# FFN on one core: the next tile's rows transposed one block at a time inside the last block of the gate and up products

## What was changed

Inside block 10 a transposed block follows each group, in the ring of four banks, so the ring's order has four more places per tile. ScalarE writes the first high part in block 10 and the other three ahead of the last SiLU; VectorE writes low part `g-1` behind the sums of group `g` (for `g = 1` behind the reciprocal and two normalizations too), and the last one behind the block. In tile 0 the inverse transforms 1, 2 and 3 all follow block 9, where 2 and 3 followed block 10. The last tile has no transposes.

```diff
-IFFT_AFTER = {8: [0], 9: [1], 10: [2, 3]}
+IFFT_AFTER = {8: [0], 9: [1, 2, 3]}
...
@@ c_names (the order of the steps on each engine)
-        if j >= 2:
-            pe.append(f"dn{j - 2}")
+            pe += [f"dn{j - 2}"] if j >= 2 and g == KT - 1 else []
+            if j == NI - 1:
+                pe.append(f"tr{g}")
+                dve += [f"rlo{g - 1}"] if g else []
...
-            act += [f"silu{j - 1}"] + (["y0", "y1"] if j == 1 else []) + [f"hi{j - 1}"]
+            act += [f"silu{j - 1}"] + (["y0", "y1"] if j == 1 else []) + (["rhi0"] if j == NI - 1 else []) + [f"hi{j - 1}"]
...
-    pe += [f"tr{k}" for k in range(KT)]
-    act += [f"silu{NI - 1}"] + [f"rhi{k}" for k in range(KT)] + [f"hi{NI - 1}"]
+    act += [f"rhi{k}" for k in range(1, KT)] + [f"silu{NI - 1}", f"hi{NI - 1}"]
     pool += [f"mul{NI - 1}", f"lo{NI - 1}"]
-    dve += [f"rlo{k}" for k in range(KT)] + ["norm2", "norm3"]
+    dve += [f"rlo{KT - 1}", "norm2", "norm3"]
@@ c_ring
             order += [("gate", j, g), ("up", j, g)]
+            if j == NI - 1:
+                order.append(("tr", g))
@@ ScalarE
-            def after_gate(t, j, first):
+            def operand_hi(t, k):
+                act.wait_ge(pe_c, PC.at(t, f"tr{k}"))
+                nc.scalar.activation(rhs[:, 0, k], ps[:, bank[True]["tr", k]], ACT.Copy).then_inc(act_c, AC.step(f"rhi{k}"))
+
+            def after_gate(t, j, first, last=False):
+                if j == NI and not last:
+                    for k in range(1, KT):
+                        operand_hi(t, k)
                 if j:
                     silu(t, j - 1, first)
+                if j == NI - 1 and not last:
+                    operand_hi(t, 0)
@@ VectorE
+            def operand_lo(t, k):
+                dve.wait_ge(act_c, AC.at(t, f"rhi{k}"))
+                tt(rhs[:, 1, k], ps[:, bank[True]["tr", k]], rhs[:, 0, k].bitcast(F32), ALU.subtract
+                   ).then_inc(dve_c, VC.step(f"rlo{k}"))
+
-            def ffn(t, first):
+            def ffn(t, first, last=False):
...
                             norm_factors(t)
                             layer_norm(t, 0)
                             layer_norm(t, 1)
+                        if j == NI - 1 and not last:
+                            operand_lo(t, g - 1)
...
-                next_from_ring(t)
+                operand_lo(t, KT - 1)
                 layer_norm(t, 2)
                 layer_norm(t, 3)
@@ TensorE, left and bank_free
+                if name == "tr":
+                    return dve_c, VC.at(t, f"rlo{j}")
...
                 if n >= 4:
-                    pe.wait_ge(*left(t, ring[first][n - 4]))
+                    before = ring[first][n - 4]
+                    if last and before[0] == "tr":
+                        before = ring[first][n - 8]
+                    pe.wait_ge(*left(t, before))
                 elif not first:
-                    pe.wait_ge(dve_c, VC.at(t - 1, f"rlo{n}"))
+                    pe.wait_ge(*left(t - 1, ring[first][n - 4]))
@@ TensorE, ffn
+                        if j == NI - 1 and not last:
+                            if g == 0:
+                                pe.wait_ge(ld_stage, t * 16 + 16 * (2 * NT + 2))
+                            bank_free(t, ("tr", g), first)
+                            transpose(g, bank[True]["tr", g], pe_c, PC)
...
-                for k in () if last else range(KT):
-                    if k == 0:
-                        pe.wait_ge(ld_stage, t * 16 + 16 * (2 * NT + 2))
-                    pe.wait_ge(*left(t, ring[first][k - 4]))
-                    transpose(k, NBANK // 2 + k, pe_c, PC)
```

More of the change, by code:

```diff
@@ L919, in after_gate, with ffn @@
                                          ).then_inc(act_c, AC.step("std"))
-            def ffn(t, first, start):
+            def ffn(t, first, start, last=False):
                 for j in range(start, NI + 1):
@@ L925, in ffn @@
                         before_gate(t, j, first)
-                    after_gate(t, j, first)
+                    after_gate(t, j, first, last)
             def ffn_head(t, end):
@@ L933, in ffn_head @@
                         after_gate(t, j, False)
-            def next_from_ring(t, first):
-                transposed_hi(lambda k: NBANK // 2 + k, pe_c, lambda n: PC.at(t, n), AC, act_c)
-                hidden_hi(t, NI - 1, first)
             act.wait_ge(gu_scaled, 1)
@@ L943, in _ @@
             ffn(0, True, 0)
-            next_from_ring(0, True)
+            hidden_hi(0, NI - 1, True)
             extra(NT, ACT_C_END, True)
@@ L948, in _ @@
                 ffn(t, False, TURN)
-                next_from_ring(t, False)
+                hidden_hi(t, NI - 1, False)
                 ffn_head(t + 1, TURN)
-            ffn(NT - 1, False, TURN)
+            ffn(NT - 1, False, TURN, True)
             hidden_hi(NT - 1, NI - 1, False)
@@ L1344, in ffn @@
                         layer(t, j)
-            def next_from_ring(t):
-                transposed_lo(lambda k: NBANK // 2 + k, act_c, lambda n: AC.at(t, n), VC, dve_c)
             dve.wait_ge(gu_scaled, 1)
             ffn(0, True)
-            next_from_ring(0)
+            operand_lo(0, KT - 1)
             dve.wait_ge(dve_c, VC.at(0, "rlo3"))
@@ L1356, in _ @@
                 ffn(t, False)
-                next_from_ring(t)
+                operand_lo(t, KT - 1)
                 layer_norm(t, 2)
                 layer_norm(t, 3)
-            ffn(NT - 1, False)
+            ffn(NT - 1, False, True)
             layer_norm(NT - 1, 2)
@@ L1542, in left, with bank_free @@
                 return dve_c, VC.at(t, f"{name}{j}_{step[2]}")
-            def bank_free(t, step, first):
+            def bank_free(t, step, first, last=False):
                 n = ring[first].index(step)
                 if n >= 4:
-                    pe.wait_ge(*left(t, ring[first][n - 4]))
+                    before = ring[first][n - 4]
+                    if last and before[0] == "tr":
+                        before = ring[first][n - 8]
+                    pe.wait_ge(*left(t, before))
                 elif not first:
-                    pe.wait_ge(dve_c, VC.at(t - 1, f"rlo{n}"))
+                    pe.wait_ge(*left(t - 1, ring[first][n - 4]))
                 elif n < 2:
@@ L1554, in bank_free, with partial @@
                     pe.wait_ge(dve_b, VB.at(NT - 1, f"rlo{n}"))
-            def partial(t, j, g, first):
+            def partial(t, j, g, first, last):
                 for i, name in enumerate(("gate", "up")):
@@ L1560, in partial @@
                         pe.wait_ge(prep_gu, j + 1)
-                    bank_free(t, (name, j, g), first)
+                    bank_free(t, (name, j, g), first, last)
                     if j == 0 and i == 0:
@@ L1585, in ffn @@
                     for g in range(KT):
-                        partial(t, j, g, first)
+                        partial(t, j, g, first, last)
                         if 2 <= j < stop:
                             mm = down(t, j - 2, g, first)
+                            if g == KT - 1:
+                                mm.then_inc(pe_c, PC.step(f"dn{j - 2}"))
                         elif j < 2 and not first:
                             down(t - 1, NI - 2 + j, g, False).then_inc(pe_c, PC.step(f"prev{j}_{g}"))
-                    if 2 <= j < stop:
-                        mm.then_inc(pe_c, PC.step(f"dn{j - 2}"))
+                        if j == NI - 1 and not last:
[3 more added lines that the diff above has]
+                            transpose(g, bank[True]["tr", g], pe_c, PC)
                     if first and j in IFFT_AFTER:
```

## The computation

```python
x = _layernorm(x + attn(x))
w_gu = dequant_fp4(gate_up)            # scale per group of 128 inputs
gate_up = einsum('bsh,oh->bso', x, w_gu)
gate, up = gate_up[..., :1408], gate_up[..., 1408:]
h = silu(gate) * up
y = einsum('bsi,hi->bsh', h, w_down)
x = _layernorm(x + y / rms(y))
```

## Where the time went without the edit

| | |
|---|---|
| median of 3 runs | 992.99 us (992.72 to 993.39) |
| profiled execution | 991.36 us, span 989.6 us, granted clock 0.994 |
| busy share of the span | PE 96%, DVE 69%, ACT 42%, POOL 29% |
| tile 1, block 10: first gate matmul starts | 815.04 us |
| tile 1, block 10: group 1's first matmul, its sum on VectorE | 816.63 us, 817.37 us |
| tile 1, last down matmul of block 10 starts | 821.16 us |
| tile 2, first gate matmul starts | 824.96 us |
| ends of tiles 0, 1, 2: first product behind the transposes | 749.38, 824.96, 899.55 us |

### Its profile

The page is one execution under the profiler, slowest core; times in us unless marked ns, Lnnn a source line. Parts: engine busy times, 40 slices in busy tenths (PEclk is TensorE's granted clock), DMA queues, the critical chain, the costliest instruction groups (busy, mean ns, idle before and its releaser), DMA issues.

```text
span 989.6 us, 12977 instructions
## 1 busy us (share of the span) xinstructions
PE 945.6 (96%) x4320; PEld 778.8 (79%) x4320; DVE 682.4 (69%) x1085; ACT 411.5 (42%) x682; POOL 287.6 (29%) x227
## 2 busy tenths in 40 slices
PE   4899999999999999999999998999999999999994
PEld 4888887887888888888888886787877877877873
DVE  6867989888876642323322489986677697697695
ACT  3622333323244434323422442435435545545545
POOL 5500000000002103600540078436942343443442
PEclk9999999999999999999999999999999999999998
DMA  6202122132217511200120232231113003002002
GB/s 259 67 20 107 64 94 103 58 149 106 85 64 275 193 64 43 77 10 22 68 81 0 89 104 62 87 106 43 43 44 128 0 2 127 0 0 85 1 1 86
DMA packets 26157, 74.60 MB, mean 75 GB/s; under 512 B 2816, under 2 KB 2944, under 8 KB 24960
## 3 DMA queue, kind: packets, MB, share of 16 engines
q1 hardware_dynamic: 21504, 57.26, 16.1%
q0 software_dynamic: 4608, 16.78, 4.6%
HBM read 53.06 MB, written 20.97 MB: 75 GB/s over the span
## 4 chain that ended last, share of the span: by engine, by line
PE 79%; DVE 11%; POOL 4%; issue 3%; ACT 2%; DMA 1%; ACTq 0%; SPq 0%; DVEq 0%; POOLq 0%
PE ps L1411 22%; PE ps L1413 21%; PE ps L1412 21%; PE ps L1567 7%; PE ps L1568 7%; DVE praw L1226 2%; DVE praw L1228 2%; POOL wrk L546 2%; DVE praw L1223 1%; DVE hid L1261 1%; DVE praw L1294 1%; POOL arena L656 1%; POOL act_h L652 1%; DMA ev<-wT_d 1%; POOL arena L552 1%
## 5 line engine op out<-in xcount | busy, mean ns | idle before, releaser
L1411 PE MATMUL ps<-rhs,arena 128*128 128x512 f32 x576 | 224.7, 390 | 0.9 <-DVE rhs L1151 0.9
L1294 DVE SCALAR_TENSOR_TENSOR praw<-ps,gus,praw 128x512 f32<-128x512 f32 x264 | 183.2, 745 | 60.7 <-PE ps L1568 57.4
L1412 PE MATMUL ps<-rhs,arena 128*128 128x512 f32 x576 | 224.3, 389 | 0.0
L1413 PE MATMUL ps<-rhs,arena 128*128 128x512 f32 x576 | 224.2, 389 | 0.0
L1261 DVE TENSOR_TENSOR hid<-act_h,hid 128x512 fp32r<-128x512 f32 x64 | 57.4, 897 | 168.9 <-ACT hid L811 168.9
L1567 PE MATMUL ps<-rhs,arena 128*128 128x512 f32 x352 | 139.2, 395 | 3.0 <-DVE rhs L1255 2.5
L1568 PE MATMUL ps<-rhs,arena 128*128 128x512 f32 x352 | 137.2, 390 | 0.0
L1411 PEld LDWEIGHTS ps<-rhs,arena 128*128 128x128 f32 x576 | 108.1, 188 | 24.1 <-DVE rhs L1151 1.7
L1413 PEld LDWEIGHTS ps<-rhs,arena 128*128 128x128 f32 x576 | 108.2, 188 | 22.8
L1412 PEld LDWEIGHTS ps<-rhs,arena 128*128 128x128 f32 x576 | 108.2, 188 | 22.0
L731 ACT ACTIVATE ev<-ps 128x512 f32<-128x512 f32 x96 | 57.1, 597 | 149.1 <-PE ps L1413 127.6
(11 more groups left out here) (174 smaller groups left out, 1470.6 us busy)
## 6 DMA issues: line engine op xcount, KB each, us to landing
praw<-w_d POOLq DMA_DIRECT2D x18, 512.0 KB, 4.7
wrk<-w_d POOLq DMA_DIRECT2D x14, 512.0 KB, 4.5
ev<-wT_d SPq DMA_DIRECT2D x4, 1024.0 KB, 6.4
stage<-xT_d SPq DMA_DIRECT2D x4, 1024.0 KB, 4.8
spill_t<-wrk SPq DMA_DIRECT2D x8, 512.0 KB, 3.1
spill_g<-ev SPq DMA_DIRECT2D x8, 512.0 KB, 3.4
spill_u<-wrk SPq DMA_DIRECT2D x8, 512.0 KB, 2.6
stage<-spill_t SPq DMA_DIRECT2D x4, 1024.0 KB, 5.5
```

The lines of the kernel that those rows point to most:

```text
L1294: stt(acc(j, i), ps[:, bank[first][name, j, g]], gus[:, 2 * j + i, g:g + 1], acc(j, i), ALU.mult, ALU.add).then_inc(dve_c, VC.step(f"{name ...
L1411: nc.tensor.matmul(o, w_h, x_h, start=first, stop=False)
L1412: nc.tensor.matmul(o, w_h, x_l, start=False, stop=False)
L1413: return nc.tensor.matmul(o, w_l, x_h, start=False, stop=last)
```

## On the chip

Slower: a run takes 0.97% more time than it did.

| | before | after |
|---|---|---|
| median | 993.07 us (992.72 to 993.39, 4 runs) | 1002.95 us (1001.25 to 1003.14, 4 runs) |
| ratio | | 1.0097, 95% interval 1.0084 to 1.011 |
| profiled execution | 991.36 us, span 989.6 us | 1001.25 us, span 999.4 us |
| busy TensorE, VectorE | 945.6, 682.4 us | 946.1, 683.7 us |

A forecast was written before the change was run, and what follows sets the result against it. TensorE was taken to bound the kernel, busy almost without a break. Losses of 6.8 us at the ends of tiles 1 and 2 plus 3 us at tile 0's end made about 9 to 10 us: 1001.5 us, range 997 to 1005.

The forecast's parts named there:

- What the change could save: At three tile ends, some 1.7 us of TensorE's wait around the transposes is removable: at most 5 us.
- The ends of tiles 1 and 2: VectorE's chain to low part 0, then 2.94 us per group, starts the next tile 2.8 us later at each end.
- The term that was mis-sized: ScalarE's last SiLU behind four high parts delays the next tile's first partial sums: another 0.6 us or so per end.
- Tile 0's end: Chain behind three inverse transforms about 1.2 us; ScalarE's table load and square roots delay tile 1's third gate product some 2 us.
- The last tile: It has no transposes and changes by nothing.
- The sum: All tile ends together: 6.8 + 3, about 9 to 10 us slower; 90% chance of slower by over 0.2%.

## Review

### Why the prediction was right

**The main cause.** The kernel became 9.9 us slower (1002.95 us against 993.07) because TensorE waits for PSUM banks that hold transposed blocks until VectorE has written their low parts; at tile 0's end it also waits for ScalarE's first partial sum. Before the change all transposes stood behind the block, and nothing in the block needed their banks. Now gate product 2 of the last block needs the bank of transposed block 0, product 3 that of block 1, the next tile's first product that of block 2. At tile 1's end those waits are 2.50, 0.59 and 0.67 us, at tile 2's 2.50, 0.58 and 0.59. With the bank released by ScalarE's high part instead (the kernel then leaves out the low part of the operand in tiles 1 to 3), VectorE's instructions and order the same, the kernel took 997.10 us, and each of these tile ends took 2.3 us less. That shows the hold, and excludes that the block simply has more work than VectorE can do.

**What the change could save: right, and small.** The prediction set the removable wait at 1.7 us per tile end. After the change a group of four transposes cost little on TensorE (the next product started 0.35 us behind the first of them, 820.50 to 820.85 us). Product 2 could have started at 822.57 + 0.35 = 822.92 and started at 825.66; counted in the same way the three delays are 2.7, 0.9 and 0.9 us, 4.5 in all. From the block's first product to the next tile it took 12.68 us, so without the delays it would be 8.2, against 9.92 before: the old wait of 1.7 us did go, and was outweighed. With only tile 0's inverse transforms moved and the transposes left together, tile 1 started 1.2 us earlier, though that came back within the tile (993.37 us in all, against 993.14).

**The ends of tiles 1 and 2: right.** The prediction had a chain on VectorE (two sums, reciprocal, two normalizations, low part 0) and then a loop of 2.94 us per group, with the next tile 12.9 us behind the block's first product, 2.8 us later than before. Measured: loops of 2.92 and 3.01 us, 12.68 us, and 2.76 and 2.92 us lost. Within a loop the errors cancel: the sums start 0.86 us behind the product (0.74 predicted), the low part 1.32 us behind the sums (1.41), and the next product 0.74 us behind the low part (0.79). With the two normalizations moved ahead of the sums, where VectorE had idled 2.2 us, the first wait fell from 2.50 to 0.95 us and the kernel took 1000.35 us. So about 1.6 us of each of these ends is the place of the normalizations; the rest is the loop itself.

**The term that was mis-sized.** The prediction added 0.6 us to each of these ends, since ScalarE's last SiLU stands behind all four high parts and would release the first partial sum late. No such wait is in the trace: the copy started at 834.17 us, and the product that needs its bank followed the one before it at 834.89. It was just in time, because the products themselves were late: with the banks released by the high parts the same product waited 1.25 us for that copy. So the two delays run side by side, and the prediction added them; 0.6 us at each of two ends is 1.2 us too much. The same mechanism does hold where more stands behind it: at tile 0's end, with a table load (1.28 us) and four square roots (0.85 us) in between, the wait was 1.91 us, and putting the SiLU ahead of the last high part cut it to 0.70 us.

**Tile 0's end: right.** Predicted 1.2 us until tile 1 starts and some 2 us behind that, for ScalarE's table load and square roots ahead of the first partial sum; measured 0.93 and 2.43 us. VectorE's work for an inverse transform took 1.7 us, where the prediction had 1.6. The Trainium skill, page "ScalarE: Activation LUTs", section "What ACT_TABLE_LOAD costs", gives 1283 ns for a load and 1380 ns more for a drain. The trace agrees with the load (1.28 us) and shows no such drain around it: the instruction ahead ended at 753.40 us, the load started at 753.42, the square roots at 754.72. The prediction's term of 1.28 us alone was the one that fits.

**The last tile: right in the sum, not in the reason.** The prediction said that nothing changes there. In fact the ring's order now has the fourth up product wait for the sum of gate product 2, behind the normalizations:

```profile
977.95 2.72 DVE L1302 SCALAR_TENSOR_TENSOR praw<-ps,gus,praw 128x512 f32<-128x512 f32 x4
...
978.75 0.50 PE L1584 MATMUL ps<-rhs,arena 128*128 128x512 f32 x1 [1.25 <-DVE praw L1302]
...
985.59 0.50 PE L1423 MATMUL ps<-arena 128*128 128x512 f32 x1 [0.65 <-POOL arena L659]
```

Before the change TensorE waited twice at the end for the hidden values' low part from GpSimd instead:

```profile
971.46 0.50 PE L1411 MATMUL ps<-arena 128*128 128x512 f32 x1 [0.83 <-POOL arena L656]
...
975.68 0.50 PE L1411 MATMUL ps<-arena 128*128 128x512 f32 x1 [1.21 <-POOL arena L656]
```

The new wait of 1.25 us took the place of 0.83 + 1.21 - 0.65 = 1.39 us of these, and from tile 3's first product to the end it took 90.30 us against 90.05.

**The sum: close, in part by luck.** The terms add up to 9.8 us, which would be 1002.8; the prediction named 1001.5 without saying why it went lower. Of the 9.8 us between the two profiled executions, 5.7 are at the ends of tiles 1 and 2 (6.8 predicted), 3.4 at tile 0's end (3.2), 0.25 in the last tile (nothing predicted) and 0.5 stand ahead of all changed code. So scatter and two small terms made up for the 1.2 us that didn't come.

**What remains.** With the bank freed early the kernel was still 4.0 us above the one before: 2.5 us at tile 0's end (70.74 against 68.20 us from the transforms to a common point in tile 1) and 0.7 us at each later end (75.26 against 74.59). Of the 2.5 us, 0.8 go to a stretch at half clock, which neither the kernel before nor the changed one had there in its profile. Behind the rest its trace shows waits for ScalarE's first partial sum (2.84 us at tile 0's end, 1.25 and 1.16 us at the others). At the later ends some 0.4 us of them may come from this kernel itself: GpSimd's product in the SiLU's chain took 1.70 us there, beside low parts that read SBUF, and 1.29 after the change. A kernel with that wait removed as well was not run, so that it is all of the rest is argued and not shown.

### What to carry to other kernels

Moving work into a gap is only free if its result leaves its buffer as fast as the ring turns: count from the write of the bank to its last reader, with all that stands ahead of that reader in its engine's order, and compare it with the ring's period. Here the hidden transposes saved 1.7 us per end and made three delays of 4.5 us in all. If such a step is put in, what isn't urgent (here two normalizations) goes into the reader's idle time ahead of it, which won 1.6 us per end, and a long chain of another engine (here the SiLU) goes ahead of a copy, which cut one wait from 1.91 to 0.70 us. Neither alone was enough (1000.35 and 1001.81 us against 993.14 before), and both together were not run.

### What the runs showed of the hardware

Two normalizations on VectorE took 1.79 us at tile 1's end after the change (823.22 us), while GpSimd multiplied from 823.01 to 824.27 us, and 1.00 us with the normalizations moved ahead, where GpSimd was idle. The Trainium skill, page "SBUF — State Buffer", section "Who interferes with whom", says that an instruction of this kind on VectorE can take a port pair that it shares with GpSimd, so that one blocks the other for a whole instruction; the two durations agree with it.

TensorE's granted clock fell to half, 1.2 GHz, for a few us behind some of the long waits. With the normalizations moved ahead it fell right behind the wait of 1.90 us at tile 0's end. The columns are the stretch, its length, busy time of PE, its weight loads, DVE, ACT and POOL, the granted clock, DMA share and GB/s:

```profile
761.00:763.00 2.00, 2.00 (x6) 1.57 (x5) 2.00 (x4) 0.00 (x0) 0.00 (x0) 0.50 0.73 272
```

Matmuls of 512 columns then started 0.43 us apart and not 0.225. From the third gate product of tile 1 to the wait for GpSimd it took 803.88 - 759.19 = 44.69 us there, and 800.06 - 756.20 = 43.86 us after the change, 0.8 us more without a new wait. From tile 0's end on, the profiled executions show four such drops: this one, one behind the wait of 2.84 us in the kernel with the bank freed early, and two behind waits of 2.50 and 2.52 us in the kernel with the last SiLU ahead. Each began within 1 us of the end of its wait. The changed kernel's profile has waits of 1.91 and 2.50 us in the same places and no drop, so such a wait doesn't always bring one; its three other runs had a mean clock of 0.989 to 0.990 against 0.993 and were 1.6 to 1.9 us longer. The kernel before and the one with the transforms moved alone had from there on neither a wait over 1.3 us nor a drop while TensorE worked. That the waits bring on the drops is suggested by this and not shown. It is why the stretches between two ends were compared, and not only the totals.
